# Key bias through column 0 of the centred query, LayerNorm elementwise work on ScalarE and GpSimd, and another order of steps

**Trace summary.** The page is one execution under the profiler, slowest core; times in us unless marked ns, Lnnn a source line. Parts: engine busy times, 40 slices in busy tenths (PEclk is TensorE's granted clock), DMA queues, the critical chain, the costliest instruction groups (busy, mean ns, idle before and its releaser), DMA issues.

```text
span 413.4 us, 8411 instructions
## 1 busy us (share of the span) xinstructions
PE 372.9 (90%) x3025; PEld 275.4 (67%) x3034; DVE 268.9 (65%) x772; ACT 248.1 (60%) x497; POOL 131.7 (32%) x136
## 2 busy tenths in 40 slices
PE   8989899799999999958979884998899999999996
PEld 7676454345547854637657663876677888898895
DVE  1498322638566779885999899779776535443344
ACT  1445574445764848456767976588788786626421
POOL 0040000605615865654136767261140140111000
PEclk9999999999999999998989999799999999999999
DMA  7806372998998299519930050000000000000000
GB/s 262 318 18 190 116 270 91 203 285 215 230 299 195 78 207 211 199 56 206 203 56 0 2 204 0 2 0 2 0 2 26 2 2 2 25 2 1 27 0 27
DMA packets 58263, 43.78 MB, mean 106 GB/s; under 512 B 36711, under 2 KB 47471, under 8 KB 57966
## 3 DMA queue, kind: packets, MB, share of 16 engines
q1 hardware_dynamic: 50968, 38.98, 37.4%
q10 hardware_dynamic: 6869, 4.23, 3.5%
q0 software_dynamic: 384, 0.03, 0.1%
HBM read 21.28 MB, written 21.92 MB: 105 GB/s over the span
## 4 chain that ended last, share of the span: by engine, by line
PE 68%; DVE 18%; issue 6%; ACT 4%; ACTq 2%; DMA 1%; DVEq 0%
PE ps L1191 14%; PE ps L1005 7%; PE ps L1031 7%; PE ps L1069 7%; PE ps L1174 4%; PE ps L1176 3%; PE ps L1175 3%; PE ps L984 3%; PE ps L989 3%; DVE qT L688 2%; PE ps L1053 2%; PE ps L937 2%; PE ps L1033 2%; DVE mx L770 2%; DMA skew_scratch<-RP 1%
## 5 line engine op out<-in xcount | busy, mean ns | idle before, releaser
L652 ACT ACTIVATE RP<-ps,RL 128x512 f32<-128x512 f32 x64 | 43.6, 687 | 36.6 <-PE ps L1176 35.9
L903 DVE SCALAR_TENSOR_TENSOR x<-ps,RL,x 128x128 f32<-128x128 f32 x128 | 36.0, 344 | 43.1 <-PE ps L1191 41.5
L1191 PEld LDWEIGHTS ps<-RE,RP 128*128 128x128 f32 x512 | 61.0, 192 | 3.4 <-issue 1.5
L1191 PE MATMUL ps<-RE,RP 128*128 128x128 f32 x512 | 62.7, 276 | 0.2 <-DVE x L903 0.2
L1069 PE MATMUL ps<-outV,RT 128*128 128x128 f32 (+1 forms) x320 | 43.4, 296 | 6.6 <-DVE y L788 4.9
L1005 PEld LDWEIGHTS ps<-RP 64*64 64x64 f32 x1024 | 29.3, 132 | 28.2 <-issue 23.4
L1069 PEld LDWEIGHTS ps<-outV,RT 128*128 128x128 f32 (+1 forms) x320 | 41.4, 210 | 9.8 <-issue 9.6
L436 POOL TENSOR_TENSOR RS<-RS,fac 128x1232 f32<-128x1232 f32 x16 | 36.4, 2273 | 34.9 <-DVE fac L780 34.3
L432 POOL TENSOR_TENSOR RS<-RS,mx 128x1232 f32<-128x1232 f32 x16 | 36.4, 2272 | 34.8 <-DVE mx L770 34.7
L1005 PE MATMUL ps<-RP 64*64 64x140 f32 x1024 | 41.7, 288 | 6.3 <-DVE RP L756 2.8
L1031 PE MATMUL ps<-keysA,qT 128*128 128x512 f32 (+1 forms) x96 | 43.2, 531 | 3.8 <-DVE RS L764 3.6
(11 more groups left out here) (155 smaller groups left out, 700.6 us busy)
## 6 DMA issues: line engine op xcount, KB each, us to landing
skew_scratch<-RP SPq DMA_DIRECT2D x64, 280.0 KB, 4.6
RS<-skew_scratch SPq DMA_DIRECT2D x32, 308.0 KB, 6.2
vo_scratch<-RW ACTq DMA_DIRECT2D x1, 2464.0 KB
outV<-vo_scratch SPq DMA_DIRECT2D x4, 576.0 KB, 6.9
x<-in_x SPq DMA_DIRECT2D x4, 256.0 KB, 9.1
RE<-in_ew SPq DMA_DIRECT2D x1, 1024.0 KB, 4.8
RP<-in_ew SPq DMA_DIRECT2D x1, 1024.0 KB, 7.4
out<-x SPq DMA_DIRECT2D x4, 256.0 KB, 2.3
```

The source lines that it names most:

```text
L652: nc.scalar.activation(ehT[:, k, :], ps[:, e1_bank(g, k), :], ACT.Silu, bias=eb1[:, k:k + 1]).then_inc(eh_done, 1)
L903: last = nc.vector.scalar_tensor_tensor(x[:, t, :], ps[:, e2_bank(g, e), D * k:D * k + D], weights(g)[:, k, e:e + 1], x[:, t, :], ALU.mult ...
L1191: last = nc.tensor.matmul(ps[:, e2_bank(g, e), D * k:D * k + D], ehT[:, 2 * e + i, P * k:P * k + P], ew2[:, 2 * e + i, :], start=(i == 0), ...
```

**Timings so far.**

| | before |
|---|---|
| median of 3 runs | 416.23 us (415.85 to 416.58) |
| profiled execution | 415.2 us, span 413.4 us, mean granted clock 0.983 |
| TensorE matmul (PE) busy | 372.9 us, 90% of the span |
| VectorE (DVE) busy | 268.9 us, 65% |
| ScalarE (ACT) busy | 248.1 us, 60% |
| GpSimd (POOL) busy | 131.7 us, 32% |
| chain that ended last | PE 68%, DVE 18%, issue 6%, ACT 4% |

**Task.**

```python
def xattn(q, k, v, mask, Wq, Wk, Wv, Wr, ub_w, vb_w, head_w, Wo, ln_g, ln_b):
    hq, hk, hv = heads(q @ Wq), heads(k @ Wk), heads(v @ Wv)      # 16 heads of 64
    attn = einsum('bidn,bjdn->bijn', hq, hk)                       # content
    attn += shift(einsum('bidn,jdn->bijn', hq, head_r))            # position, head_r = pos_emb @ Wr
    attn += einsum('bjdn,d->bjn', hk, ub_w)[:, None]               # content bias: one value per key and head
    attn += shift(einsum('jdn,d->jn', head_r, vb_w))[None]
    attn = softmax(where(mask, -1e9, attn / sqrt(128)), axis=2)    # over the 77 keys
    out = einsum('bijn,bjdn->bidn', attn, hv) * sigmoid(q @ head_w)[:, :, None]
    return layernorm(out @ Wo + q) * ln_g + ln_b

def ffn(x):        # weights rounded to -1, 0, 1 times a scale; activations to 8 bits by their row maximum
    return bitlinear(silu(bitlinear(x, w_gate)) * bitlinear(x, w_up), w_down)

x = x + xattn(layernorm(x), ctx, ctx, mask, ...)
x = x + ffn(layernorm(x))
x = x + gelu(layernorm(x) @ ctx.T) @ ctx       # 77 context rows of the token's batch
x = x + mixture(x)                             # router, top 2 of 8 experts, 128 -> 256 -> 128
```

**Patch.** The weights lose their row 0: wq, wqT and the head weights are used as w[f] - w[0]. The centred features sum to zero, so this changes no product with them, and feature 0 then meets zeros. Its place in the query is filled with 1.0, and row 0 of the content weights with ub, so the content product carries the bias. The `ub` step, with its product, splits and 12 DMAs, is gone; GpSimd makes the differences in `pre`. Two pieces of elementwise work change engines: the scale and residual add of the attention's LayerNorm (`yn`) from VectorE to GpSimd, and the normalization for the feed-forward layer from VectorE (in `fi`) to ScalarE (a new step `fn`). ORDER is new throughout.

```diff
             def pre(_):        # GpSimd
                 ...
+                link(nc.gpsimd.memset(qtok[:, :, 0:1], 1.0))
                 ...            # rstd0 of the four groups
+                    pool.wait_ge(in_a, 16)
+                    pool.wait_ge(in_small, 16 * 3)
+                    link(nc.gpsimd.tensor_copy(a0, wqT[:, :, 0]))
+                    link(nc.gpsimd.tensor_tensor(wqT[:, :, 1:D], wqT[:, :, 1:D], a0.unsqueeze(2).to_broadcast([P, PAIRS, D - 1]), ALU.subtract))
+                    nc.gpsimd.tensor_copy(wqT[:, :, 0], ubt.to_broadcast([P, PAIRS])).then_inc(wqT_ready, 1)
+                    pool.wait_ge(in_wq, 16 * 2)
+                    nc.gpsimd.tensor_tensor(wq, wq, wq0, ALU.subtract).then_inc(wq_ready, 1)
+                    both = [a.unsqueeze(1).to_broadcast([P, B, NH]) for a in (hw_in, hw0)]
+                    nc.gpsimd.tensor_tensor(keysG[:, :, NJ:NJG], both[0], both[1], ALU.subtract).then_inc(hw_ready, 1)
-                def ub_step(_):
-                    pool.wait_ge(in_mask, 16 * 3)
-                    for k in range(3):
-                        pool.wait_ge(u_done, k + 1)
-                        for b in range(B):
-                            r = J + B * k + b
-                            pool.dma_start(view(mov[r:r + 1, 0:NJ], J), uparts[0:NH, k, J * b:J * b + J]).then_inc(u_rows, 16)
                 ...
+                def yn_step(g):
+                    pool.wait_ge(yx_done, g + 1)
+                    ys = y[:, GT * (g % 2):GT * (g % 2) + GT, :]
+                    link(nc.gpsimd.tensor_tensor(ys, ys, gbc[:, :].unsqueeze(1).to_broadcast([P, GT, D]), ALU.mult))
+                    pool.wait_ge(xb_done, g + 1)
+                    nc.gpsimd.tensor_tensor(x[:, tiles(g), :], ys, x[:, tiles(g), :], ALU.add).then_inc(x1_done, 1)
             # ScalarE
-                    act.dma_start(ubb, d["ub"]).then_inc(in_small, 16)
-                    for b in range(B):
-                        act.dma_start(keysG[:, b, NJ:NJG], d["headw"]).then_inc(in_const, 16)
+                    act.dma_start(ubt, d["ub"]).then_inc(in_small, 16)
+                    act.dma_start(hw_in, d["headw"]).then_inc(in_small, 16)
+                    act.dma_start(hw0, d["headw"][0].partition_broadcast(P)).then_inc(in_small, 16)
+                    act.dma_start(wq0, d["wq"][0].partition_broadcast(P)).then_inc(in_wq, 16)
                 ...
+                def fn_step(g):
+                    act.wait_ge(ln_rstd, norms["fs", g] + 1)
+                    if g == 0:
+                        act.wait_ge(c_done, 3 * 2 * GT)
+                    else:
+                        act.wait_ge(full6, use6["fq", g - 1] + 1)
+                    normalized(lambda t: xf[:, t % GT, :], lambda t: x[:, t, :], g).then_inc(fn_done, 1)
             # VectorE
-                def normalize(dst, g, k):
-                    dve.wait_ge(ln_rstd, k + 1)
-                    for i in range(GT):
-                        t = GT * g + i
-                        last = nc.vector.tensor_scalar(dst[:, i, :], x[:, t, :], mean_of(t), rstd_of(t), ALU.subtract, ALU.mult)
-                    return last
                 ...
-                            last = nc.vector.tensor_scalar(qtok[:, t % 8, :], x[:, t, :], mean_of(t), rstd0[:, t:t + 1], ALU.subtract, ALU.mult)
+                            last = nc.vector.tensor_scalar(qtok[:, t % 8, 1:D], x[:, t, 1:D], mean_of(t), rstd0[:, t:t + 1], ALU.subtract, ALU.mult)
                 ...
-                def ub_step(_):
-                    dve.wait_ge(in_mask, 16 * 3)
+                def ms_step(_):
+                    dve.wait_ge(in_mask, 16 * 2)
                     nc.vector.tensor_copy(stat[0:J, :, :].rearrange("p t a -> p (t a)"), mask8[0:J, :]).then_inc(mask_done, 1)
-                    dve.wait_ge(u_ready, 1)
-                    ...         # three bf16 parts, six instructions
-                def yn_step(g):
-                    ...         # the two instructions of the new yn_step above, on VectorE
                 def fi_step(g):
-                    if g == 0:
-                        dve.wait_ge(c_done, 3 * 2 * GT)
-                    else:
-                        dve.wait_ge(full6, use6["fq", g - 1] + 1)
-                    link(normalize(xf, g, norms["fs", g]))
+                    dve.wait_ge(fn_done, g + 1)
                     link(nc.vector.tensor_reduce(out=am[:, s], in_=xf, axis=AX.X, op=ALU.max, apply_absolute_value=True))
             # TensorE
-                    pe.wait_ge(in_a, 16)
+                    pe.wait_ge(wqT_ready, 1)
                     for n in range(NH):
                         ...
+                    pe.wait_ge(wq_ready, 1)
-                def ub_step(_):
-                    pe.wait_ge(in_small, 16)
-                    for g in range(PAIRS):
-                        last = nc.tensor.matmul(ps[0:NH, U_BANK, 0:BJ], ubb[:, g, :], hkT[:, g, :], start=(g == 0), stop=(g == PAIRS - 1))
-                    last.then_inc(u_ready, 1)
                 def c_step(t):
                     if t == 0:
-                        pe.wait_ge(u_rows, 16 * SEL)
+                        pe.wait_ge(hw_ready, 1)
```

More of the change, by code:

```diff
@@ L45 @@
 BR = 7
-SEL = 3 * B
-MROWS = J + SEL
 SCALE = float(D) ** -0.5
@@ L70 @@
 ORDER = """
-ha0 hb0 ha1 bd0 bd1 hb1 bd2 bd3 bd4 bd5 hb2 ha2 bd6 bd7 ha3 bd8 bd9 hb3 bd10 bd11 bd12 hb4 bd13 bd14 rd0 ha4 bd15 bd16 bd17 rd1 bd18 bd19 rd2 ub0 qw0 hb5 ha5 bd20 hb6 bd21 bd22 bd23 ha6 bd24 hb7 rd3 bd25 bd26 ha7 bd27 ha8 c0 bd28 hb8 mx0 c1 bd29 mx1 ex0 c2 bd30 nm0 rd4 bd31 bd32 rd5 vi0 vi1 mx2 hb9 bd33 bd34 ex1 rd6 bd35 c3 ha9 pt0 ha10 nm1 pu0 hb10 mx3 bd36 bd37 pt1 ex2 ex3 bd38 c4 bd39 c5 hb11 nm2 mx4 ha11 bd40 pu1 rd7 bd41 nm3 pv0 pt2 bd42 bd43 ex4 pv1 c6 mx5 ha12 nm4 pu2 mx6 bd44 hb12 bd45 pt3 pv2 ex5 pu3 nm5 bd46 pt4 ex6 rd8 rd9 pv3 pu4 bd47 hb13 nm6 c7 bd48 ya0 bd49 mx7 ha13 c8 xb0 bd50 rd10 bd51 mx8 rd11 ex7 yx0 c9 bd52 mx9 hb14 bd53 yn0 ha14 bd54 pt5 nm7 bd55 ex8 fs0 bd56 ha15 bd57 c10 mx10 hb15 ex9 bd58 bd59 fi0 pv4 fx0 bd60 c11 bd61 mx11 pu5 nm8 nm9 bd62 rd12 bd63 pt6 fq0 ex10 pv5 rd13 nm10 pu6 fg0 pt7 pv6 fg1 fh0 xb1 pu7 ft0 fg2 pv7 vi2 fh1 ya1 ft1 fg3 pt8 fh2 yx1 fd0 c12 pu8 ft2 mx12 fh3 fd1 pt9 yn1 fd2 ft3 fs1 ex11 c13 fd3 ex12 fi1 gs0 pu9 pv8 rd14 fx1 pt10 fq1 mx13 gx0 ex13 nm11 pv9 c14 nm12 gn0 mx14 pu10 fg4 pt11 pv10 nm13 pu11 fg5 gh0 fh4 pv11 vi3 ex14 rd15 ya2 xb2 ft4 pt12 go0 pu12 rs0 fh5 yx2 fd4 c15 ft5 nm14 pt13 pu13 yn2 fs2 rx0 pv12 mx15 pt14 pu14 fd5 rn0 fi2 pv13 sp0 ex15 nm15 fg6 fx2 rh0 pv14 fg7 fh6 fq2 pt15 ft6 fh7 rl0 pu15 fd6 fg8 m0.0 ft7 pv15 sp1 ya3 fh8 m0.1 fd7 m0.2 rw0 gs1 fg9 xb3 m0.3 yx3 rb0 m0.4 gx1 n0.0 yn3 ft8 fh9 fs3 m0.5 n0.1 gn1 fd8 fg10 m0.6 fi3 gh1 fh10 m0.7 go1 n0.2 ft9 fg11 ft10 m0.8 fx3 m0.9 fd9 fh11 rs1 n0.3 fq3 m0.10 fd10 fg12 m0.11 ft11 rx1 m0.12 fh12 n0.4 fd11 rn1 gs2 m0.13 n0.5 fg13 rh1 m0.14 ft12 gx2 rl1 n0.6 fg14 gn2 fh13 m0.15 fd12 gh2 m1.0 n0.7 go2 ft13 m1.1 m1.2 fd13 m1.3 m1.4 rw1 m1.5 rs2 fg15 rb1 fh14 n1.0 m1.6 ft14 fh15 m1.7 rx2 m1.8 n1.1 fd14 ft15 m1.9 n1.2 m1.10 fd15 rn2 gs3 m1.11 m1.12 rh2 m1.13 m1.14 n1.3 gx3 m1.15 rl2 n1.4 gn3 m2.0 gh3 n1.5 m2.1 n1.6 m2.2 n1.7 m2.3 go3 m2.4 m2.5 m2.6 rw2 m2.7 m2.8 rs3 rb2 rx3 n2.0 m2.9 n2.1 m2.10 n2.2 m2.11 n2.3 m2.12 n2.4 rn3 m2.13 m2.14 rh3 m2.15 m3.0 rl3 m3.1 m3.2 n2.5 m3.3 n2.6 m3.4 m3.5 m3.6 m3.7 rw3 n2.7 m3.8 m3.9 rb3 n3.0 n3.1 m3.10 n3.2 m3.11 m3.12 n3.3 m3.13 n3.4 m3.14 n3.5 m3.15 n3.6 n3.7
@@ new lines @@
```

(53 more changed lines are left out.)

**Effect.** Faster: a run takes 4.2% less time than it did.

The changed kernel took 398.68 us, the median of 4 runs (396.82 to 400.68), against 416.4 us before: 17.7 us less, a ratio of 0.9577 (95% interval 0.953 to 0.9625).

A forecast was written before the change was run, and what follows sets the result against it. TensorE was taken to bound most of the kernel, waiting for VectorE where the change acts. The sum was 416.2 - 4.3 - 9.5 - 1 + 0.6 = 402.0 us, range 394.5 to 409.5 us.

The forecast's parts named there:

- the largest term: Between 150 and 300 us, TensorE wins back somewhat less than half of its 22.8 us idle, about 9.5 us.
- The bias step: On the chain, TensorE loses the bias product, 16 passes and 4.26 us, with the splits and twelve DMAs before the first content product.
- gaps and clock: On TensorE, the higher clock and the gaps around the bias product win back about 1 us.
- Where VectorE was slow: VectorE's moved instructions are slower than their shape suggests: 818 ns at L688, against 339 ns where tokens are first normalized.
- The step that failed: Normalizations, residual add and scale take 23.4 us off VectorE's 128.7; TensorE was expected to win back about 9.5 us.
- its rival: GpSimd queues the residual add behind 2.3 us softmax passes, feed-forward layers start some 5 us later; about 420 us, slower 0.06.
- an earlier start of the softmax: The new order starts the softmax earlier, moving part of VectorE's load out of the crowded stretch; no size of its own.
- The other terms: Added work: about 7.8 us on ScalarE and an estimated 10 us on GpSimd, both with room between 150 and 300 us.
- The differences that GpSimd makes at the start: At the start, GpSimd's differences finish before their products are due, costing at most 1 us; 0.6 us in the sum.

**Why the prediction was right, and which step of it was not.**

**The time.** 402.0 us with a range of 394.5 to 409.5 was forecast, and 398.68 us was measured (0.9577 of the time before, 0.953 to 0.9625). The direction and the size were right. One step in the middle was not, and it hid because several parts changed at once. The size is in part luck: the largest term, 9.5 us of TensorE's idle time won back, was taken as a share of its 22.8 idle us and not worked out.

**The bias step.** Forecast: 4.26 us of TensorE work on the chain disappears, with perhaps 1 us of gaps and clock. The bias alone, in the old order, made the kernel 6.0 us faster (410.5 against 416.5 us). That step held, with a little more than forecast; the profiled executions show 2.8 us less TensorE busy time and 2.2 us less beside it, so how it splits is not settled.

**Where VectorE was slow.** Forecast: the moved instructions are slower than their shape accounts for (818 ns in the mean where the same shape takes 339 ns elsewhere). This is so, and the timeline shows why: in the kernel before four normalizations took 6.99 us beside four GpSimd instructions in a row, and each of them ended within 0.1 us after one of the four had. The Trainium skill, page SBUF — State Buffer, section Who interferes with whom, says that VectorE and GpSimd share one pair of SBUF ports as an exclusive lock, and that the engine that comes second is blocked fully; a `tensor_scalar` in a 2-port mode can take the lock, and an instruction with two SBUF inputs contends with a GpSimd instruction that reads SBUF. The trace agrees: the reduction of 128x1232 elements, which has one input, stayed between 1406 and 1437 ns, also where GpSimd was at work all the while, whereas the residual add, with two, went from 693 to 2622 ns. But this was not what the move gained in the new order: with this work put back on VectorE there, no normalization took over 367 ns and one residual add 2620 ns, and the kernel still lost 9.5 us.

**The step that failed.** Forecast: taking 23.4 us off VectorE gives TensorE 9.5 us of its idle time back, as if that followed from the move. It does not. With the move alone, in the old order and with the old bias step, the kernel took 419.2 us, 0.7% more than before; beside the changed bias it was 412.3 us, where the bias alone gives 410.5 us. In the first of these VectorE lost 18.0 us of busy time and gained 16.5 us of standing idle: 9.0 us at the statistics, waiting for the sum that GpSimd now makes, and 7.5 us at the row maximum, waiting for ScalarE's normalization. While VectorE made these values itself, there was nothing to wait for but its own queue. The forecast named this queueing as its rival (the sum queues behind GpSimd's 2.3 us softmax passes, about 420 us for the whole change) and gave a slower kernel 6%. In the old order the queueing came, at 201 to 206 us for one: a softmax pass of 2.25 us, then scale and add, with VectorE idle for 3.75 us. Its price did not: the whole change in the old order took 412.3 us and not 420.

**What made the move pay.** The order of steps. All of the new code in the old order took 412.3 us; the new order takes the same code to 398.7 us, 13.7 us less. With the elementwise work still on VectorE the new order gives only 2.3 us (410.5 to 408.2 us), and putting this work back in the new order costs 9.5 us. So neither the move nor the order has a price of its own: the gain lies in the pair. The forecast named an earlier start of the softmax (the first content product went from 88.5 to 74.9 us, 5.1 us of it by the bias alone) but gave the order no term in its sum. Of the 13.7 us by which the order shortens the profiled span, 7.0 us are TensorE standing still less, and 6.7 us are less busy time on the same products, beside a granted clock that over 150 to 300 us rose from 0.95 to 0.98. The forecast had about 1 us for the clock and the gaps around the bias step together; the clock's own price was not measured by a run.

**The main cause of the 17.7 us**, then: 6.0 us from the bias work that is gone, and 11.8 us (410.5 to 398.7 us) from elementwise work that VectorE no longer does, together with an order in which, among other things, other work of VectorE stands between the moved producer and its consumer. Two runs show that this distance matters. Closing it in the new order (statistics right behind the add, row maximum right behind the normalization; GpSimd's short standard deviation step moved along with the statistics) gave 417.0 us, 18.4 us more, with VectorE waiting 12.4 us for the two producers and TensorE 13.7 us instead of 2.8 us for the score additions behind them. Opening it in the old order cut the waits from 16.5 to 0.9 us and the time from 412.3 to 408.1 us. Distance alone is not sufficient: 9.4 us of the new order's 13.7 are not had by it, and which of the order's many other moves bring them stays open. Closing the distances cost 18.4 us, more than the 12.4 us of VectorE's waits, so the two runs do not give one price for it.

**The other terms.** ScalarE was forecast to take 7.8 us more for the 16 normalizations, which is their durations added up (16 x 492 ns, as measured, is 7.9 us); the instructions overlap, and the busy time was 6.6 us, as the row of the same shape before the change had it. GpSimd was forecast at about 10 us and took 10.2 us. In busy time both had room; what the sum on GpSimd costs is its place in the queue. The differences that GpSimd makes at the start were to cost at most 1 us, 0.6 us in the sum, and cost nothing that the trace shows: the last of them ended at 30.50 us, and the first product that needs one started at 36.48 us. That product did start 0.9 us later than before (35.54 us), but the delay stood in TensorE's work ahead of it: 56 matmuls took 5.70 us where they had taken 4.12 us, and the granted clock between 26 and 30 us was 0.58 and 0.56 there, mostly the lower of its two levels (1.2 GHz), against 1.00 (2.4 GHz) in the kernel before.

**What to carry to other kernels.**

Work moved from an engine that takes its instructions in order can turn from busy time into a wait in the same queue, unless its consumer stands far enough back (here 18.0 us of busy time became 16.5 us of waits); check the idle time of the relieved engine by what ended it, and not its busy time. A move and a reorder should be tried in all four combinations, as each of them alone may show nothing or a loss (here, beside the changed bias, the move alone +1.8 us, the order alone -2.3 us, both together -11.8 us). Compare an instruction's minimum with its maximum in the trace before pricing it, and look what ran beside the long ones (here 334 and 2377 ns); what the neighbour costs the kernel is still another question, as TensorE may not be waiting.

**What the runs showed of the hardware.**

GpSimd and VectorE serialize on some instructions and not on others. In the kernel before, a 128x128 `tensor_scalar` from SBUF to SBUF had a median of 342 ns and a maximum of 2377 ns, and a 128x16 product with two SBUF inputs went from 174 to 2072 ns in the changed kernel; the reductions of 128x1232 elements stayed between 1406 and 1437 ns and the statistics between 261 and 295 ns. It goes both ways: where the scale (128x512, 160.09 us in the kernel before) had started first, GpSimd's softmax pass beside it took 2.63 us instead of 2.25 us. In the new order with the normalization on VectorE no instance of it exceeded 367 ns, while one residual add took 2620 ns and the 128x16 product up to 2075 ns: which instruction is held depends on the schedule. Beyond that, the granted clock of these single executions over 150 to 300 us was 0.98 with 135.0 us of busy TensorE in the changed kernel, 0.95 with 127.2 us in the kernel before, and 0.93 with 128.4 us in the kernel with the closed distances.
